# Gates on the inner units of the experts, and second layers summed in one bank with W2 stationary

## What was changed

Each token's gate weights are split into three bfloat16 parts (`gate_parts`), transposed (`turn_gates`), copied to `gt`, and multiplied by constant 0/1 matrices (`spread`), which puts the weight of an expert on each partition that holds one of its inner units, for 512 tokens. VectorE multiplies `hid` by that (`weighted`), in place. The second layers then have W2 stationary, move 512 tokens, and all experts of a lane accumulate in one half of the partitions of `heads_t`, together with the gated biases (`expert_biases`). ScalarE copies the sum, TensorE transposes it back (`out_rows`), and VectorE adds it (`rows_add`). ffn2 packs its inner units without padding into 11 pieces of up to 128. ScalarE takes over the activations that VectorE did in ffn0 (second layers of the four experts) and ffn3; the lanes alternate more often. The set-up loads W2 of ffn2 in the new layout by small transfers, and builds the 0/1 matrices.

```diff
-            def experts_out(st, L, r, parts_of, E, bias=None):
-                for tp in range(2):
-                    ps = pair.take(pe, st, L.n, "out", r, tp)
-                    for a in range(2):
...
-                        for e in range(E):
-                            ops = parts_of(e)
-                            for k, (hid, w2, rows) in enumerate(ops):
-                                mm = pe.matmul(o[:, e * 64:(e + 1) * 64], hid[0:rows, t * P:(t + 1) * P], w2,
-                                               start=bias is None and e == 0 and k == 0, stop=True, skip_group_check=True)
+            def turn_gates(st, L):
+                pe.wait_ge(*gates_ready.at(st, L.n))
+                ps = pair.take_one(pe, st, L.n, "gt").bitcast(BF16)
+                for t in range(NT):
+                    mm = pe.transpose(ps[:, t * P:(t + 1) * P], L.gp[:, t, :], identb[:, :])
+                mm.then_inc(*pair.fill(st, L.n, "gt"))
+
+            def spread(st, L, a, sels):
+                rows = 64 if st == "ffn3" else 32
+                ps = pair.take(pe, st, L.n, "g", a)
+                for j, sel in enumerate(sels):
+                    r = slice(rows * j, rows * j + rows)
+                    mm = pe.matmul(ps[0:sel.shape[1], j * 512:(j + 1) * 512], sel[r, :], L.gt[r, :], start=True, stop=True)
+                mm.then_inc(*pair.fill(st, L.n, "g", a))
+
+            def expert_biases(st, L):
+                rows, c = 64 if st == "ffn3" else 32, BIAS_COLS[st]
+                for k in range(3):
+                    pe.matmul(heads_t[L.half, :], bias_p[0:rows, k, c:c + 64], L.gt[0:rows, :], start=k == 0, stop=False)
+
+            def out_rows(st, L):
+                pe.wait_ge(*acc_copied.at(st, L.n))
+                ps = pair.take(pe, st, L.n, "wo")
+                for t in range(NT):
+                    mm = pe.transpose(ps[:, t * 64:(t + 1) * 64], L.att[L.half, 2, t * P:(t + 1) * P], W("ident")[L.half, L.half])
+                mm.then_inc(*pair.fill(st, L.n, "wo"))
...
-            def ffn_relu(st, L, g, E, w1, w2, bias, rounds):
+            def ffn_relu(st, L, g, E, w1, w2, sel):
...
-                for r in range(rounds):
-                    for a in range(4):
-                        e = 8 * r + 2 * a
-                        project(st, L, ("h", r, a), 0, [(w1, (e + j) * 128, (e + j + 1) * 128) for j in range(2)])
+                for a in range(4):
+                    first(a)
                     yield
-                    for a in range(4):
-                        pe.wait_ge(*pair.read(st, n, ("h", r, a)))
-                    experts_out(st, L, r, lambda e: [(L.hid[:, e, :], W(w2, P, (8 * r + e) * 64, (8 * r + e) * 64 + 64), P)], 8, bias)
+                turn_gates(st, L)
+                yield
+                pe.wait_ge(*pair.read(st, n, "gt"))
+                expert_biases(st, L)
+                spread(st, L, 0, [sel[:, j, :] for j in range(2)])
+                yield
+                for a in range(E // 2):
+                    if a + 1 < E // 2:
+                        spread(st, L, a + 1, [sel[:, 2 * a + 2 + j, :] for j in range(2)])
                     yield
+                    pe.wait_ge(*pair.read(st, n, "g", a))
+                    e = 2 * a
+                    pe.matmul(heads_t[L.half, :], W(w2, P, e * 64, e * 64 + 64), L.hid[:, e % 8, :], start=False, stop=False)
+                    yield
+                    pe.matmul(heads_t[L.half, :], W(w2, P, e * 64 + 64, e * 64 + 128), L.hid[:, e % 8 + 1, :], start=False,
+                              stop=e + 2 == E).then_inc(*hid_used.inc(st, n, a))
+                    yield
+                    if a + 4 < E // 2:
+                        first(a + 4)
+                        yield
+                out_rows(st, L)
...
+            def weighted(st, L, a, hidden):
+                dve.wait_ge(*pair.filled(st, L.n, "g", a))
+                rows, n = hidden.shape[0], hidden.shape[1]
+                dve.tensor_tensor(hidden, hidden, pair.view(st, L.n, "g", a)[0:rows, 0:n], ALU.mult).then_inc(*pair.free(st, L.n, "g", a))
...
+            def acc_out(st, L, last):
+                act.wait_ge(*hid_used.at(st, L.n, last))
+                copy(L.att[L.half, 2, :], heads_t[L.half, :]).then_inc(*acc_copied.inc(st, L.n))
```

More of the change, by code:

```diff
@@ L37 @@
 HALF = HID // 2
-ROWS2 = 96
+ROWS2 = HALF
+NC2 = -(-8 * HID // P)
 NEG = -3.0e38
@@ L98, with pieces2 @@
 LOADED = WHOLE_AT["cos"][0]
+BIAS_COLS = {"ffn0": 0, "ffn1": 64, "ffn3": 128}
 STAGES = ["tok", "sparse", "ffn0", "l1", "ffn1", "l2", "causal", "ffn2", "l3", "ffn3"]
 CHUNK = 1024
+def pieces2():
+    at, out = 0, []
+    while at < 8 * HID:
+        m = min(P - at % P, HALF - at % HALF)
+        out.append((at // P, at // HALF, at % P, at % HALF, m))
+        at += m
+    return out
+PIECES2 = pieces2()
 class Signal:
@@ L271, in audio_tower @@
         w_ca = sb("w_ca", [P, CHIP_N], BF16)
-        bias3 = sb("bias3", [3, BIAS_N], BF16)
+        bias_p = sb("bias_p", [64, 3, 192], BF16)
+        f2_w2 = sb("f2_w2", [P, NC2, 64])
+        f0_w3 = sb("f0_w3", [P, 3, 64])
+        f0_be2 = sb("f0_be2", [P, 2])
+        f0_be2x = sb("f0_be2x", [P, 4])
+        sel8s = sb("sel8s", [P, 8])
+        sel16s = sb("sel16s", [P, 16])
+        sel0 = sb("sel0", [P, 2, P], BF16)
+        sel1 = sb("sel1", [P, 8, P], BF16)
+        sel2 = sb("sel2", [P, 8, HID], BF16)
+        sel3 = sb("sel3", [P, 16, P], BF16)
         identb = sb("identb", [P, P], BF16)
@@ L327, in __init__ @@
                 self.att = part(4096, 2048).rearrange("p (a c) -> p a c", a=4)
+                self.gt = part(5632, 256, BF16)
+                self.half = slice(64 * n, 64 * n + 64)
                 self.parts = part(0, 2304, BF16).rearrange("p (t a d) -> p t a d", t=12, a=6)
@@ L358, in audio_tower @@
         red = sb("red", [P, 2, 64])
+        bias_t = prod[0:64, 0:192]
         def start_signal(name):
@@ L744, in ffn0 @@
                 pe.wait_ge(*pair.read(st, n, "s1"))
-                ps = pair.take(pe, st, n, "s2")
-                pe.matmul(ps[:, 0:512], W("f0_s2", 64), L.hid[0:64, 5, :], start=True, stop=True).then_inc(*pair.fill(st, n, "s2"))
+                ps = pair.take_one(pe, st, n, "s2")
+                pe.matmul(ps, W("f0_s2", 64), L.hid[0:64, 5, :], start=True, stop=True).then_inc(*pair.fill(st, n, "s2"))
                 for a in range(2):
                     pe.wait_ge(*pair.read(st, n, ("e1", a)))
-                    ps = pair.take(pe, st, n, "e2", a)
+                    ps = pair.take_one(pe, st, n, "e2", a)
                     for j in range(2):
                         e = 2 * a + j
-                        mm = pe.matmul(ps[0:64, j * 512:(j + 1) * 512], W("f0_e2", P, e * 64, e * 64 + 64), L.hid[:, e, :],
+                        mm = pe.matmul(ps[64 * j:64 * j + 64, :], W("f0_e2", P, e * 64, e * 64 + 64), L.hid[:, e, :],
                                        start=True, stop=True)
@@ L755, in ffn0, with first @@
                 yield
-                pe.wait_ge(*pair.read(st, n, "s2"))
[L757 to L764, removed]
-            def ffn_relu(st, L, g, E, w1, w2, bias, rounds):
+                turn_gates(st, L)
+                yield
+                pe.wait_ge(*pair.read(st, n, "gt"))
+                spread(st, L, 0, [sel0[:, a, :] for a in range(2)])
+                expert_biases(st, L)
+                yield
+                pe.wait_ge(*pair.read(st, n, "s2"))
+                pe.matmul(heads_t[L.half, :], f0_w3[:, 2, :], L.hid[:, 4, :], start=False, stop=False)
+                yield
+                pe.wait_ge(*pair.read(st, n, "g", 0))
+                pe.matmul(heads_t[L.half, :], f0_w3[:, 0, :], L.att[:, 0, :], start=False, stop=False)
+                yield
+                pe.matmul(heads_t[L.half, :], f0_w3[:, 1, :], L.att[:, 1, :], start=False, stop=True).then_inc(*hid_used.inc(st, n, 0))
+                yield
+                out_rows(st, L)
+            def ffn_relu(st, L, g, E, w1, w2, sel):
                 n = L.n
+                def first(a):
+                    project(st, L, ("h", a), 0, [(w1, (2 * a + j) * 128, (2 * a + j + 1) * 128) for j in range(2)])
                 turn_features(st, L, 0)
@@ L860, in ffn2, with cols, first @@
                 st, n = "ffn2", L.n
+                sel = sel2[:, :, :].rearrange("p e r -> p (e r)")
+                def cols(c):
+                    return slice(P * c, min(P * c + P, 8 * HID))
+                def first(c):
+                    ps = pair.take(pe, st, n, "h", c)
+                    a, b = cols(c).start, cols(c).stop
+                    mm3(pe, ps[0:b - a, 0:512], SW("f2_w1", a, b), L.xt[0])
+                    mm3(pe, ps[0:b - a, 512:1024], SW("f2_w3", a, b), L.xt[0]).then_inc(*pair.fill(st, n, "h", c))
                 turn_features(st, L, 0)
@@ L865, in ffn2 @@
                 yield
[L866 to L871, removed]
-                    yield
[L873 to L876, removed]
-                    yield
```

(167 more changed lines are left out.)

106 lines of the change are left out of this document (56 added, 50 removed), and 1 row of the table WHOLE.

## The computation

```python
# L0_ffn: 4 experts of three layers (64->128->64->64), and a shared one (64->64->128->64)
gates = softmax(x @ gW + gb); topv, topi = top_k(gates, 2); topw = softmax(topv)
return shared + sum_e(topw_e * (relu(relu(x @ eW1 + eb1) @ eW2 + eb2) @ eW3 + eb3))
# L1_ffn: 8 experts (64->128->64)
for e in range(8):
    h = gelu(xn @ W1[e] + b1[e]);  y_e = h @ W2[e] + b2[e];  y = y + y_e * w_full[..., e, None]
# L2_ffn: 8 experts (64->170->64), no biases
for e in range(8):
    hh = silu(flat @ w1[e].T) * (flat @ w3[e].T);  out = out + weights[:, e:e+1] * (hh @ w2[e].T)
# L3_ffn: 16 experts (64->128->64), then a layer norm
h = relu(einsum('bsh,ehf->bsef', x, w1) + b1);  expert_out = einsum('bsef,efh->bseh', h, w2) + b2
y = x + sum_topk(topk_w * expert_out)
```

## Where the time went without the edit

| | |
|---|---|
| time, median of 3 | 7383.58 us |
| profiled execution, own time | 7365.75 us |
| its span | 7363.9 us |
| TensorE matmul busy | 5764.2 us (78%), 33472 instructions |
| VectorE busy | 3987.3 us (54%) |
| ScalarE busy | 2093.7 us (28%) |
| GpSimd busy | 262.2 us (4%) |
| chain of work that ended last | TensorE 71%, VectorE 21%, issue 3%, ScalarE 3% |
| mean granted TensorE clock | 0.777 of full speed |

### Profiler output for the unedited kernel

How to read it: one execution, slowest core, us unless ns; L and a number is a source line. 1 busy time by engine, 2 the same in 40 slices (tenths; PEclk the granted TensorE clock), 3 DMA queues, 4 the chain that set the end, 5 groups by cost and what they waited for, 6 DMA issues and landing times.

```text
span 7363.9 us, 84409 instructions
## 1 busy us (share of the span) xinstructions
PE 5764.2 (78%) x33472; PEld 3237.2 (44%) x33472; DVE 3987.3 (54%) x9362; ACT 2093.7 (28%) x3627; POOL 262.2 (4%) x228
## 2 busy tenths in 40 slices
PE   3787877878778787687876878768787687886888
PEld 1244542446434464344633446334463345633455
DVE  6554455545654546545465454654546545565455
ACT  1322223222233223232232322323214232141321
POOL 0000000000000000000000000000000000000000
PEclk9887777877778777786787877878778686786876
DMA  3000000000000000000000000000000000000000
GB/s 72 1 1 1 1 7 1 1 1 1 7 1 1 1 1 7 1 1 1 1 7 1 1 1 1 7 1 1 1 1 7 0 1 1 1 3 0 1 1 2
DMA packets 46008, 25.93 MB, mean 4 GB/s; under 512 B 40070, under 2 KB 44294, under 8 KB 45452
## 3 DMA queue, kind: packets, MB, share of 16 engines
q1 hardware_dynamic: 45580, 20.08, 1.2%
HBM read 15.66 MB, written 4.42 MB: 3 GB/s over the span
## 4 chain that ended last, share of the span: by engine, by line
PE 71%; DVE 21%; issue 3%; ACT 3%; DMA 1%; POOL 0%; SPq 0%; DVEq 0%; ACTq 0%
PE pair L728 14%; PE pair L544 8%; PE heads_bank L609 6%; PE pair L580 6%; PE pair L409 4%; PE pair L410 4%; PE pair L411 4%; PE pair L490 3%; PE pair L592 2%; DVE mc_t L1334 2%; PE pair L687 1%; PE turned_bank L544 1%; PE pair L554 1%; PE pair L811 1%; PE pair L723 1%
## 5 line engine op out<-in xcount | busy, mean ns | idle before, releaser
L930 ACT ACTIVATE prob_t<-pair 128x512 f32<-128x512 f32 (+3 forms) x1560 | 841.9, 576 | 1186.4 <-PE pair L580 483.6
L490 PE MATMUL pair<-identb,arena 128*128 128x128 bf16 x2304 | 265.3, 305 | 1083.5 <-ACT arena L911 700.7
L728 PE MATMUL pair<-whole,arena 128*128 128x64 f32 (+2 forms) x5760 | 1057.6, 362 | 0.0
L728 PEld LDWEIGHTS pair<-whole,arena 128*128 128x128 f32 (+2 forms) x5760 | 1008.5, 272 | 83.8 <-issue 70.9
L544 PE MATMUL pair<-arena 32*128 32x512 f32 (+3 forms) x3024 | 974.2, 643 | 18.8 <-DVE prod L1663 17.9
L1334 DVE TENSOR_REDUCE mc_t<-pair 128x1 f32<-128x512 f32 (+2 forms) x1080 | 642.4, 642 | 352.2 <-PE pair L544 248.6
L580 PE MATMUL pair<-q_t,arena 32*128 32x512 f32 (+3 forms) x2240 | 784.6, 640 | 4.3 <-DVE q_t L1352 4.2
L490 PEld LDWEIGHTS pair<-identb,arena 128*128 128x128 bf16 x2304 | 227.5, 140 | 1113.5 <-ACT arena L911 745.2
L1447 DVE TENSOR_TENSOR prod<-pair,rows 128x1024 f32<-128x1024 f32 (+2 forms) x192 | 188.2, 980 | 749.1 <-PE pair L728 749.1
L911 ACT ACTIVATE arena<-arena 128x512 bf16<-128x512 bf16 (+1 forms) x160 | 114.4, 715 | 1652.9 <-DVE arena L1300 1652.9
L409 PE MATMUL pair<-xt,w_ab 128*128 128x512 bf16 (+2 forms) x1200 | 518.4, 432 | 9.4 <-DVE prod L1663 4.6
(11 more groups left out here) (324 smaller groups left out, 8217.0 us busy)
## 6 DMA issues: line engine op xcount, KB each, us to landing
x<-in_x SPq DMA_DIRECT2D x16, 384.0 KB, 4.2
prob_t<-in_split SPq DMA_DIRECT2D x6, 512.0 KB, 3.4
whole<-in_whole SPq DMA_DIRECT2D x1, 2774.0 KB
skew<-prob_t SPq DMA_DIRECT2D x1, 2264.0 KB, 26.6
out<-rows SPq DMA_DIRECT2D x16, 128.0 KB, 1.9
scan_t<-skew SPq DMA_DIRECT2D x1, 1224.0 KB, 6.2
rope<-in_whole SPq DMA_DIRECT2D x8, 64.0 KB
prob_t<-in_split SPq DMA_DIRECT2D x16, 32.0 KB, 2.1
```

What stands on the lines that cost most here:

```text
L490: mm = pe.transpose(ps[:, s * 512 + t * P:s * 512 + (t + 1) * P], L.parts[:, src * NT + t, 2 * s:2 * s + 2, :].rearrange("p a d -> p (a d) ...
L728: mm = pe.matmul(o[:, e * 64:(e + 1) * 64], hid[0:rows, t * P:(t + 1) * P], w2, start=bias is None and e == 0 and k == 0, stop=True, skip_ ...
L930: act.activation(pb, ps, ACT.Exp, scale=0.25 if st == "causal" else 1.0).then_inc(*pair.free(st, i, "e", jt, h))
```

## Expected

TensorE was taken to bound the kernel where the change acts. Savings of 79 and 13 us less 15 of additions gave some 77 us a turn; less 14 of waits, 63, or 504 us in eight turns: 6880 us, range 6670 to 7100.

## Measured

New time over old: 0.9196, so faster.

The changed kernel takes 6782.18 us (6765.58 to 6786.74), against 7371.24 us before on the same chip: a ratio of 0.9196, 95% interval 0.9168 to 0.9224, or 589 us less. The forecast was 6880 us, in a range of 6670 to 7100.

The account below looks back on a forecast made before the run.

Parts of the forecast that it names:

- TensorE bounds the expert stages: Where the change acts, TensorE was taken as the bound: 71% of the chain, busy 92.0 of 95.6 us in the third expert stage.
- Second layers from 129 to 50 us a turn, by overlap of the two lanes: Experts' second layers on TensorE: alternating lanes' products in different array columns overlap, 50 us a turn, 79 saved.
- mixed clock: Second layers on TensorE: part fast, part slow clock, allowed for with incomplete pairing in the 50 us a turn.
- ffn2's 11 pieces instead of 16, 13 us a turn for the projections: Third expert stage: 11 pieces per lane instead of 16, 60 matmuls fewer at 0.22 us each, 13 us saved.
- Additions of about 15 us a turn: Added on TensorE: 74 bfloat16 matmuls spreading gates, 18 for biases (16 removed), and transposes, about 15 us a turn.
- Waits of 14 us a turn, 3 to 4 us in each stage: Four expert stages: gates not ready in time and stage tails cost 14 us a turn, 3 to 4 us each.
- 77 us a turn off TensorE: TensorE's net saving from second layers and projections after the additions, some 77 us a turn before waits.
- Start-up stayed equal: Kernel's start-up: claimed to stay about equal.

Follow-up runs that it names:

- run 587: Not a run's label: the text reads "over the run 587 us", the time given for 4864 records with tokens stationary, against 553 for 1216.

## Review

### Why the prediction was right, and which terms were off

Direction and time were right: 6880 us forecast, 6782.18 us measured, 589 us saved where 504 were forecast. The kernel became faster because the experts' second layers occupy TensorE for 361.9 us instead of 1057.6. With these products put back to tokens stationary and 64 columns moved, everything else kept, the kernel took 7151.46 us: 369 us of time for 354.5 us more of TensorE.

**TensorE bounds the expert stages.** This held as against VectorE. With the reductions over the experts left out of the kernel before, VectorE lost 287 us of work and the kernel about 20 us of time.

**Second layers from 129 to 50 us a turn, by overlap of the two lanes.** It was reasoned that W2 stationary uses 64 columns of the array, that each lane writes its own half of a bank's partitions, and that the attention's narrow products already overlap. Measured, they go from 132 us a turn (1057.6 / 8) to 45 (361.9 / 8), 87 saved where 79 were forecast. The 50 was an allowance for incomplete pairing and a mixed clock, not worked out, and came out 5 too high. That the products overlap held: with a lane issuing a spread and two products at a time, instead of one instruction in turn with the other lane, the kernel took 7006.22 us, 224 more, and two records took the 0.91 us that had held four. In that kernel they still overlapped where no spread stood between the lanes' runs of two: it was the spread, 128 columns wide, that parted them. The Trainium skill, page "TensorEngine Tiling (Array Packing)", section "When to Use Tiling", names this very step: with 64 columns to move, swap stationary and moving operand and tile the columns twofold. The trace agrees: two products of two lanes, four records, took 0.91 us.

The width of the moving operand is worth little at the fast clock. One expert over 512 tokens costs 8 records of 0.12 us (0.97 us) the old way and two records (0.91 us) the new way; over the run 587 us (4864 records, tokens stationary) against 553 (1216). The prediction had the clock only as "mixed", but it is worth four times the width. With the tokens stationary the second layers ran for 422 of 768 us at the lower level of the clock; with the lanes' products apart, for 124 of 580; in the changed kernel, for 101 of 362; in the kernel before, for 762 of 1058. Counting half of the time at the lower level as lost, which is an estimate (16 records took 3.68 us there and 2.00 at the upper level), the 406 us between tokens stationary and the changed kernel are some 206 of overlap, 161 of clock and 39 of width.

**ffn2's 11 pieces instead of 16, 13 us a turn for the projections.** This held. With 16 pieces put back the projections took 116 us more in the run, or 14.5 a turn. The kernel as a whole took 6943.34 us, 161 more or 20 a turn, since each piece also has a second layer, a spread and a share of VectorE; these had been counted for 11 pieces in the other terms.

**Additions of about 15 us a turn.** They measure 252.9 us, less 116.9 for the old bias products: 136 us, or 17 a turn. The old bias products were 32 matmuls a turn (256 in the run), where the prediction had 16 removed. It left out a small gain: the middle products of ffn0 are also written to two halves now, and take 31 us of the run instead of 58, or 3 a turn.

**Waits of 14 us a turn, 3 to 4 us in each stage.** Over the run TensorE's busy time falls by 651.6 us, 81.5 a turn, and the time by 589, 73.6 a turn: about 8 us a turn were given back. In one turn of both kernels, compared stage by stage, the four expert stages gave back 2.8, 3.3, 1.7 and 2.3 us, so they were spread over the stages as forecast, but smaller in sum. And this way of counting hides the larger cost, since time at the lower clock is booked as busy. Much of that cost has one cause, which the prediction didn't name: ScalarE computes the gates' small exponential after eight large activations of each lane, where the kernel before did it ahead of them. In ffn1, VectorE waits 13.8 us for it, TensorE is idle 5.8 us and then runs at the lower clock for some microseconds. That is why ffn1, with 4 us less of TensorE work, lasts 50.6 us against 51.3; with the exponential first it lasts 41.9. With that edit alone the kernel took 6658.83 us, 123 less: TensorE's wait for the gates fell by 83 us and its busy time by 58 (5112.6 to 5054.5).

**What it adds up to.** Against the forecast, 77 us a turn off TensorE were 81.5, and the 14 us of waits were 8: together 10.6 us a turn, the 85 us by which more was saved. Start-up stayed equal to 3 us, as forecast (the loop's first transposes come at 120.6 us before and at 123.4 after).

Gating inside the sum is no gain by itself as it was built: with the old shape and the old pieces the kernel took 7433.73 us, 70 more than the kernel before. Its second expert stage alone lasts 14.0 us a turn longer (65.3 against 51.3), gates late and the clock at 0.60. Whether it would gain with the exponential first was not run. It is what makes the rest possible, since experts can then share one accumulation and pieces can straddle two experts. From there, packing brings it to 7151.46 us and the shape to 6782.18. The new order of the lanes' turns and the activations that moved from VectorE to ScalarE are part of the 7433.73 us and were not tried alone.

### What to carry to other kernels

If a product moves 64 columns or fewer and has another like it beside it, swap the operands so that the narrow one is stationary, let two independent streams write different partition halves, and keep full-width matmuls from standing between them. A full-width matmul ahead of each stream's pair of products cost most of it here (224 of 369 us); pairs that followed each other directly still overlapped. When a small result moves onto the path, look at the order of the engine that makes it: 0.3 us of exponential behind eight large activations of each lane cost 123 us. Don't price a change by the busy time that it takes off an engine that is waiting: 287 us off VectorE were 20 us.

### What was not expected of the hardware

TensorE's clock fell to the lower level with no idle gap in its records. In ffn3 before, the engine was busy in 22.80 of 22.80 us with products of 64 float32 columns, and the granted clock was 0.51; in the stretch just before it had been 1.00. With products of 512 columns it was 0.94 over 33.00 us, 32.97 of them busy. The Trainium skill, page "TensorE: Matmul & The Clock Gate", says in its part "The HAM clock gate" that activity releases the throttle; the busy time in a profile did not show that activity here, and the measurement decides. The same shows over whole runs: of their time, second layers that move 64 columns spent 72% at the lower level in the kernel before and 55% with only the shape put back, and those that move 512 spent 28% in the changed kernel and 21% with the lanes' products apart. Weight loads filled 20.02 of the 22.80 us with narrow products and 10.95 of the 33.00 us with wide ones. What the gate looked at in the narrow products was not tried.

One part of a change can hide the price of another: packing was worth 282 us before the swap and 161 after it.
